# One query projection with an exchange on VectorE in the first attention, a narrower mask, and routing between the shared expert's halves

**Trace summary.** How to read it: one execution, slowest core, us unless ns; L and a number is a source line. 1 busy time by engine, 2 the same in 40 slices (tenths; PEclk the granted TensorE clock), 3 DMA queues, 4 the chain that set the end, 5 groups by cost and what they waited for, 6 DMA issues and landing times. The chain is left out here.

```text
span 4099.6 us, 60124 instructions
## 1 busy us (share of the span) xinstructions
PE 3473.8 (85%) x19008; PEld 2389.6 (58%) x19008; DVE 2691.3 (66%) x4048; ACT 2064.1 (50%) x4736; POOL 1933.5 (47%) x1912
## 2 busy tenths in 40 slices
PE   1969988887998788888888988888887888989868
PEld 1646575556665466666666666666665655555544
DVE  6342244444223799999999999999998344444441
ACT  0232222223123777777777777777774334444422
POOL 0023200000131799998999999898996000000035
PEclk9679989999998899999999999999999989999965
DMA  3048720001384000000000000000000000000035
GB/s 94 2 178 317 251 76 1 1 1 38 135 314 155 1 1 1 2 1 2 1 13 1 3 1 1 2 1 2 1 1 1 27 10 1 1 1 1 2 100 174
DMA packets 66605, 196.75 MB, mean 48 GB/s; under 512 B 12608, under 2 KB 37176, under 8 KB 55768
## 3 DMA queue, kind: packets, MB, share of 16 engines
q1 hardware_dynamic: 54936, 161.64, 11.5%
q0 software_dynamic: 11328, 30.95, 2.3%
HBM read 166.56 MB, written 25.99 MB: 47 GB/s over the span
## 5 line engine op out<-in xcount | busy, mean ns | idle before, releaser
L1898 DVE TENSOR_TENSOR_SCAN ssm_hs<-ssm_da,ssm_pb 128x512 f32<-128x512 f32 x1024 | 1236.6, 1208 | 3.6 <-ACT ssm_da L1737 3.6
L1437 POOL TENSOR_TENSOR ssm_hc<-ssm_hs,ssm_cb 128x1024 f32<-128x1024 f32 x512 | 1206.5, 2356 | 0.0
L1534 PE MATMUL ssm_py<-ssm_hc,ident 128*128 128x256 f32 x4096 | 1060.9, 381 | 4.1 <-POOL ssm_hc L1437 4.1
L1737 ACT ACTIVATE ssm_da<-ssm_dt,ssm_an 128x255 f32<-128x255 f32 x2048 | 871.6, 503 | 133.8 <-POOL ssm_dtu L1385 89.8
L1534 PEld LDWEIGHTS ssm_py<-ssm_hc,ident 128*128 128x128 f32 x4096 | 705.3, 191 | 80.7 <-POOL ssm_hc L1437 6.7
L1881 DVE TENSOR_TENSOR ssm_pb<-ssm_pb,ssm_dtu 128x512 f32<-128x512 f32 x1024 | 690.8, 675 | 28.8 <-PE ssm_pb L1520 26.7
L1520 PE MATMUL ssm_pb<-ssm_bst,ssm_eyeb 96*128 96x256 bf16 x2048 | 403.5, 279 | 208.8 <-DVE ssm_hs L1898 193.6
L1520 PEld LDWEIGHTS ssm_pb<-ssm_bst,ssm_eyeb 96*128 96x128 bf16 x2048 | 147.9, 98 | 484.3 <-DVE ssm_hs L1898 412.5
L1127 DVE TENSOR_REDUCE duo_mxr<-duo_ring 128x4 f32<-128x1024 f32 x128 | 156.6, 1224 | 211.7 <-PE duo_ring L858 199.5
L2367 PE MATMUL moe_pu<-moe_up,moe_xt 128*128 128x512 f32 x568 | 268.7, 596 | 1.8 <-ACT moe_xt L2493 1.8
L2239 POOL DMA_INDIRECT moe_xr<-moe_x_dram,moe_rowx x71 | 68.7, 968 | 364.1 <-PE ln_ps L2356 207.6
(11 more groups left out here) (590 smaller groups left out, 5964.0 us busy)
## 6 DMA issues: line engine op xcount, KB each, us to landing
moe_up<-in_moe_up SPq DMA_DIRECT2D x72, 1024.0 KB, 7.4
moe_down<-in_moe_down SPq DMA_DIRECT2D x72, 512.0 KB, 4.8
sw_wt<-in_sw_w SPq DMA_DIRECT2D x47, 192.5 KB, 2.8
moe_x_dram<-moe_tok SPq DMA_DIRECT2D x32, 128.0 KB
moe_yg<-moe_y_dram SPq DMA_DIRECT2D x16, 256.0 KB, 3.2
tok_w<-in_wd SPq DMA_DIRECT2D x4, 576.0 KB, 12.9
out<-h SPq DMA_DIRECT2D x1, 2056.0 KB, 6.3
tok_pix<-in_img SPq DMA_DIRECT2D x1, 2048.0 KB, 8.9
```

Source lines behind the costliest of these rows:

```text
L1437: nc.gpsimd.tensor_tensor(hc[:, n % 2, part_], hs[:, n % 2, part_], cb[:, q * NQ_ + 4 * half:q * NQ_ + 4 * half + 4, :], ALU.mult).then_in ...
L1534: ins = nc.tensor.matmul(py[:, j % 2, 0:L], k.ident[:], hc[:, n % 2, st, :], start=False, stop=(q == QN - 1 and st == NQ_ - 1))
L1737: ins = nc.scalar.activation(da[:, n % 2, 2 * m + o, 1:L], dt2[:, v, j, 1:L], ACT.Exp, scale=a_n[:, d, j, st:st + 1])
L1898: nc.vector.tensor_tensor_scan(two(hs[:, n % 2, 2 * m:2 * m + 2, :]), two(da[:, n % 2, 2 * m:2 * m + 2, :]), two(pb[:, p % 4]), 0.0, ALU.m ...
```

**Timings so far.**

- median of 3 runs: 4078.6 us
- profiled execution: 4101.34 us, its span 4099.6 us
- TensorE matmuls busy: 3473.8 us, 85%
- VectorE busy: 2691.3 us, 66%
- ScalarE busy: 2064.1 us, 50%
- first attention, 540 to 955 us: TensorE 364.39 busy of 415, VectorE 183.92, ScalarE 101.52, granted clock 0.91
- shared expert with the routing, 950 to 1090 us: TensorE 115.50 busy of 140, VectorE 48.40, ScalarE 38.97, granted clock 0.93

**Computes.**

```python
# second mixer: causal attention, 16 heads of 16, queries and keys with half a head rotated
q_lat = (x @ Wq_down).reshape(b, t, H, L)          # k_lat, v_lat alike; L = 64
q_c = einsum('bthl,ld->bhtd', q_lat, Wq_up_c)      # 8 of 16 dimensions, not rotated
q_e = einsum('bthl,ld->bhtd', q_lat, Wq_up_e)      # 8 of 16 dimensions
# rope: rot = stack((-x2, x1)) of neighbouring pairs; x * cos + rot * sin
q = concatenate([q_c, rope(q_e)], -1)
scores = einsum('bhqd,bhkd->bhqk', q, k) * scale
att = softmax(where(causal, scores, -inf));  y = (att @ v) @ Wc
# its feed-forward part: 16 experts, one for each token, and a shared expert for all
logits = x @ w_router.T;  scores = sigmoid(logits) * one_hot(top1)
masked_inputs = scores.T[:, :, None] * x[None]
expert_out = (up * silu(gate)) @ down_proj          # of masked_inputs, by expert
out = silu(x @ w_gate.T) * (x @ w_up.T) @ w_down.T + expert_out.sum(0)
```

**Change tried.** In the attention with rotation (`lat`) the second set of query weights goes, and with it half of the query's matmuls. VectorE multiplies the projection by the cosine table, writes a copy with neighbouring rows exchanged (a shuffle inside groups of 32), and then releases the slot; two more operations join them and raise a signal of their own. The mask is added behind the scores instead of ahead of them, and only to the two blocks on the diagonal. The last query's normalisation and turn go to the end of the fourth unit. The mask tiles are built behind the fold of the weights. In the feed-forward part with a shared expert, the scaling of tokens on ScalarE and the routing on VectorE are cut into pieces that stand between hidden quarters of images 0 and 2 and 3; the inversion of the routing follows image 4 instead of image 3.

```diff
-        wq, wk = sb("wq", [P, QS, C, G * P]), sb("wk", [P, A, C, G * P])
+        wq, wk = sb("wq", [P, C, G * P]), sb("wk", [P, A, C, G * P])
-        maskb, eyeb = sb("maskb", [P, 2, 3 * P], BF16), sb("eyeb", [P, P], BF16)
+        maskb, eyeb = sb("maskb", [P, 2, 2 * P], BF16), sb("eyeb", [P, P], BF16)
+        def query_set(eng, u):
+            if rope:
+                eng.wait_ge(s["turned_in"], u + 1)
+            else:
+                read_out(eng, "q", u)
+        partner = [n ^ 1 if 8 <= n < 24 else n for n in range(32)]
 # fold of the weights, tensor
-                    for m, (at, wide) in enumerate(((0, 128), (128, 64), (192, 2 * DH))):
+                    for m, (at, wide) in enumerate(((0, 64), (64, 64), (128, 2 * DH))):
 # project_query
-                    for r in range(QS):
-                        for c in range(C):
-                            ins = nc.tensor.matmul(dst[:, r, 0:T], wq[:, r, c, cols], k.x[:, c, i, :], start=(c == 0), stop=(c == C - 1))
+                    for c in range(C):
+                        ins = nc.tensor.matmul(dst[:, 0, 0:T], wq[:, c, cols], k.x[:, c, i, :], start=(c == 0), stop=(c == C - 1))
 # scores
+                def on_diagonal(scores_):
+                    return scores_[:, 0:SW].rearrange("p (t k) -> p t k", k=P)[:, 0:3:2, :]
-                    if causal:
-                        for o in range(2):
-                            if row:
-                                nc.tensor.matmul(dst1[:, o, 0:SW], eyeb[:], maskb[:, 0, :], start=True, stop=False)
-                            if col:
-                                nc.tensor.matmul(dst2[:, o, 0:SW], eyeb[:], maskb[:, 1, :], start=True, stop=False)
...
+                    if causal:
+                        for o in range(2):
+                            if row:
+                                ins1 = nc.tensor.matmul(on_diagonal(dst1[:, o, :]), eyeb[:], maskb[:, 0, :], start=False, stop=True)
+                            if col:
+                                ins2 = nc.tensor.matmul(on_diagonal(dst2[:, o, :]), eyeb[:], maskb[:, 1, :], start=False, stop=True)
 # order of a unit, tensor
-                    if 0 <= u < U and g == 3:
-                        last_turn(i)
                     if u >= G and g == 0:
                         last_out(i - 1)
...
+                    if 0 <= u < U and g == 3:
+                        last_turn(i)
 # take_projections, vector
-                    nc.vector.tensor_tensor(t1[:], src[:, 1, 0:T], rp[:, 1, :], ALU.mult)
-                    link(nc.vector.tensor_tensor(q[:, b, :], src[:, 0, 0:T], rp[:, 0, :], ALU.mult))
-                    released(nc.vector.tensor_tensor(q[:, b, :], q[:, b, :], t1[:], ALU.add), "q", u)
+                    nc.vector.tensor_tensor(q[:, b, :], src[:, 0, 0:T], rp[:, 0, :], ALU.mult)
+                    released(nc.vector.stream_shuffle(t1[:], src[:, 0, 0:T], partner), "q", u)
+                    read_out(dve, "q", u)
+                    link(nc.vector.tensor_tensor(t1[:], t1[:], rp[:, 1, :], ALU.mult))
+                    nc.vector.tensor_tensor(q[:, b, :], q[:, b, :], t1[:], ALU.add).then_inc(s["turned_in"], 1)
 # order of a unit, vector
-                    if 0 <= u < U and g == 3:
-                        last_query_norm(i)
...
-                    if 0 <= u < U and g == 3:
-                        take_turned(i)
...
                     if 0 <= u + 1 < U:
                         lower_query(u + 1)
+                    if 0 <= u < U and g == 3:
+                        last_query_norm(i)
                     if 1 <= u <= U:
                         scale_values(u - 1)
+                    if 0 <= u < U and g == 3:
+                        take_turned(i)
 # feed-forward part, tensor
-                        if i == 3:
+                        if i == 4:
                             invert()
 # feed-forward part, scalar
-                if top == "sigmoid1":
+                def scale_tokens(chunks):
                     act.wait_ge(s["gate_set"], 1)
                     act.wait_ge(s["tok_out"], NCK)
-                    for m in range(NCK):
+                    for m in chunks:
...
                         nc.scalar.activation(sg[:, n % 2, :], pu[:, n % 2, 1, 0:T], ACT.Silu).then_inc(s["sh_act"], 1)
+                        if n < J:
+                            scale_tokens(range(NCK)[5 * n:5 * n + 5])
 # feed-forward part, vector (the routing's operations are the same, now in seven functions)
+                    shared_image(0)
+                    shared_image(1)
+                    shared_hidden(2 * J)
+                    count_experts()
+                    shared_hidden(2 * J + 1)
+                    first_blocks()
+                    shared_hidden(2 * J + 2)
+                    rank_tokens()
+                    shared_hidden(2 * J + 3)
+                    place_tokens()
+                    shared_add(2)
+                    shared_hidden(3 * J)
+                    split_places()
+                    shared_hidden(3 * J + 1)
+                    mark_blocks()
+                    shared_hidden(3 * J + 2)
+                    mark_rows()
+                    shared_hidden(3 * J + 3)
+                    shared_add(3)
+                    shared_image(4)
+                    take_rows_of_slots()
+                    for i in range(5, B):
+                        shared_image(i)
```

More of the change, by code:

```diff
@@ L616, in attention_slots @@
             use("lq", i)
-        if 0 <= u < U and g == 3:
-            use("lt", i)
         if u >= G and g == 0:
@@ L627, in attention_slots @@
                 use("lk", u + 1)
+        if 0 <= u < U and g == 3:
+            use("lt", i)
     return n
@@ L637, in section_attention @@
     A = 2 if w_k2 is not None else 1
-    QS = 2 if rope else 1
     MR = 24 if rope else 16
@@ L668, in section_attention @@
         po = k.ln_ps
-        names = "w_in fq_in fk_in fv_in done built masked xl_in vl_in kb_in mp_in spread_in log_in inv_in av_done os_in og_in nlq_in pn_in".split()
+        names = "w_in fq_in fk_in fv_in turned_in done built masked xl_in vl_in kb_in mp_in spread_in log_in inv_in av_done os_in og_in nlq_in pn_in".split()
         s = {n: signal(nc, k.sems, tag + "_" + n) for n in names}
@@ L688, in section_attention @@
             fd = sb("fd", [P, 3, HEADS // 2, D])
-            fu = sb("fu", [P, 2 * (64 + 32 + DH)])
+            fu = sb("fu", [P, 2 * (32 + 32 + DH)])
         n_in = 3 + (0 if fold else 3 + (A - 1)) + (1 if rope else 0) + (1 if alpha is not None else 0)
@@ L703, in _ @@
                 else:
-                    ld(wq[:, 0], w_q)
+                    ld(wq[:], w_q)
                     ld(wk[:, 0], w_k)
@@ L742, in last_columns @@
                             read_out(pool, "lk", u - 2 * G)
-                    read_out(pool, "q", u)
+                    query_set(pool, u)
                     read_out(pool, "k", u)
@@ L794, in _ @@
                 pe.wait_ge(k.ln_free, B + 1)
-                pe.wait_ge(s["masked"], 1)
                 if fold:
@@ L799, in _ @@
                             read_out(pe, "fold", m, c)
+                pe.wait_ge(s["masked"], 1)
                 pe.wait_ge(s["built"], 1)
@@ L832, in scores @@
                     if row:
-                        read_out(pe, "q", u + 1)
+                        query_set(pe, u + 1)
                         read_out(pe, "k", u + 1)
@@ L851, in scores @@
                                 at, w = (t * P, (t + 1) * P) if causal else (t * 256, 256)
-                                ins1 = nc.tensor.matmul(dst1[:, o, at:at + w], q[r, b1, t * P:t * P + P], kk[r, b1, a, 0:w], start=not causal, stop=not causal or t == 1)
+                                ins1 = nc.tensor.matmul(dst1[:, o, at:at + w], q[r, b1, t * P:t * P + P], kk[r, b1, a, 0:w], start=not causal or t == 0, stop=not causal)
                         for o in range(2):
@@ L857, in scores @@
                                 at, q0 = (t * 256, t * P) if causal else (t * 256, 0)
-                                ins2 = nc.tensor.matmul(dst2[:, o, at:at + 256 - q0], kk[r, b2, a, t * P:t * P + P], q[r, b2, q0:256], start=not causal, stop=not causal or t == 1)
+                                ins2 = nc.tensor.matmul(dst2[:, o, at:at + 256 - q0], kk[r, b2, a, t * P:t * P + P], q[r, b2, q0:256], start=not causal or t == 0, stop=not causal)
+                    if causal:
[4 more added lines that the diff above has]
+                                ins2 = nc.tensor.matmul(on_diagonal(dst2[:, o, :]), eyeb[:], maskb[:, 1, :], start=False, stop=True)
                     if row:
@@ L1081, in _ @@
                 ln_vector(dve, small_tiles)
[L1082 to L1088, removed]
                 dve.wait_ge(s["built"], 1)
@@ L1095, in _ @@
                             if m == 0:
[L1096 to L1099, removed]
+                                ins = nc.vector.tensor_copy(wq[:, c, :], src[:, 0, :])
                             elif m == 1:
@@ L1104, in _ @@
```

(76 more changed lines are left out.)

**Effect.** The edit saved 2.6% of the run time.

The changed kernel took 3982.4 us (median of 4 runs, 3968.33 to 3991.69), beside 4076.4 us for the kernel before (4 runs, 4064.55 to 4095.49). The ratio, taken over the runs, is 0.9743, 95% interval 0.9707 to 0.978: 105 us less, give or take 15. For the experiments the microseconds are those of the ratio, and the differences of their medians lie up to 5 us off. The forecast was 3990 us, with a range of 3960 to 4025.

A forecast was written before the change was run, and what follows sets the result against it. TensorE was taken to bound the first attention and the shared expert; 26 + 14 + 4 + 11 + 17 + 15 + 7 = 94 us, taken as 88 for exposed DVE and ScalarE latencies: 3990 us, range 3960 to 4025.

The forecast's parts named there:

- Half of the query matmuls: First attention: the query projection issues half its weight loads, 0.8 us of 1.60 for each of 32 units, 26 us.
- nothing is added on the path: First attention: the exchange adds a DVE pass of about 0.43 us and a link, but no time on the path.
- The mask: First attention: cutting 256 mask matmuls from 384 columns to 256 saves a third, 14 us.
- The fold: Fold of the attention's weights: the smaller fold gives about 4 us.
- The turn of the last query: First attention: TensorE's wait of about 2.3 us an image falls to about 0.9, 8 x 1.4 = 11 us.
- The clock: Half-clock stretches behind TensorE's waits go: 17 us in the first attention, 7 us in the shared expert.
- The shared expert: Two TensorE waits of 18.8 us mostly hide, 4 us left: 15 us, plus 7 from the slow clock behind them.
- The late inversion: Routing: the later inversion still leaves three images, about 30 us, before the experts need their rows.

**Why the prediction was right in its time, and where its terms were off.**

The change made the kernel 94 us faster by the medians and 105 by the ratio (0.9743, 0.9707 to 0.978); 94 us had been summed and 88 forecast. The main cause is work taken out of TensorE's queue in the first attention: with the single query projection, the narrow mask and the smaller fold alone the kernel was 62 us faster (0.9848, 0.9776 to 0.992), with the feed-forward part alone 26 us, with the move of the last query's turn alone 24 us. In the measure that leaves the clock out (time of a run times its mean granted clock) these are 52, 8 and 8 us, together 68 of the 70 that the whole change has. At the old mean clock of 0.933 these 70 us are 75 us of time, and the other 19 to 30 us came from a higher granted clock.

- **Half of the query matmuls, 26 us forecast.** Right in size. 52 us less 20 for the mask and 4 for the fold (28.8 us at 0.70 against 20.9 at 0.76) leave 28. Doing the removed matmuls again in the changed kernel cost 20 us in the same measure, and the other 8 fit the earlier release of the query's slot, for which the scores had waited 0.54 us in 22 units: with the query projected twice and the narrow mask in both kernels, the next scores started 2.88 us after the first query matmul with the exchange on VectorE and 3.30 us after it without, 0.42 us in each of those 22 units. The forecast that nothing is added on the path missed a wait: the key projection's weight load now waits 14.6 us in all for the row maxima. It cost only some 0.2 us of each 0.54.
- **The mask, 14 us forecast.** It gave 20 us alone. The narrower matmuls gave the forecast part, 0.2 us a call; in calls with a query projection behind them another 0.19 us came with the mask's place behind the scores (3.05 instead of 3.44 us).
- **The fold, 4 us forecast.** 4 us at equal clock, 8 us on the clock it had.
- **The turn of the last query, 11 us forecast. This step failed.** It counted the wait that ended last (2.3 us of it in each image, and in eight images where the trace has seven such waits) as if nothing stood behind it. With the turn out of the way the transposes of the maxima came up, and waited for the row maxima: their wait rose from 2.5 to 12.7 us while the turn's fell from 16.3 to 4.8. Directly the move gave nothing in the first attention: 365.7 us at 0.930 and, with the turn moved alone, 342.9 at 0.995 are 340 and 341 us at full clock. What covered the mistake is the second attention, which the same move reaches and the prediction left out. Its turn's wait of 22.9 us fell to 0.4 and that for the maxima rose from 4.9 to 13.6, so at equal clock it is 10 to 13 us shorter. In time it took 541.0 us in the changed kernel's trace, but 549.0 in the two others with the moved turn, at a clock of 0.91, and 551.4 or 551.5 in the five without it.
- **The clock, 17 + 7 us forecast, 19 to 30 measured in the whole.** In the first attention the clock fell to 0.50 for some 5 us behind each of seven turns in the trace before, and the stage had 0.93; with the turn moved alone, or with useless matmuls in its wait, it had 1.00 and was 23 and 17 us shorter in the trace. The stretch behind the attention gave 5 and 4 us of that back, at 0.88 and 0.92 instead of 0.95. The Trainium skill says of TensorE's clock (TensorE: Matmul & The Clock Gate, section "What's actually happening") that the default state is throttled and activity releases it. The traces agree: in the first attention of the kernel before, the stretches at 0.50 stood behind waits of TensorE, and they went when useless matmuls filled these waits. But the kernel with the filled wait was not faster as a whole (1.0004, 0.9973 to 1.0036), so the size of this part is taken from the mean clock of whole runs and not from one trace, and its division among the stages is open.
- **The shared expert, 15 + 7 us forecast.** Right as one term: 21 us in the stage with the feed-forward part alone, 26 +/- 15 in the whole. In time at full clock it is 8 us, as much of the waits had passed at half clock. TensorE's two waits, one for ScalarE's scaling in one piece and one for the routing in one piece, went from 18.8 to 2.2 us. The late inversion cost nothing that can be seen.

So the sum held in part by luck, as errors stood against each other. Work and waits were forecast at 26 + 14 + 4 + 11 + 15 = 70 us, and 70 us at full clock were measured, but of other parts: the turn was put 11 us too high and the shared expert 7, while a stage of 10 us was left out, the mask was put 6 us too low and the query 2. The clock was forecast at 24 us and gave 19 to 30.

**What to carry to other kernels.**

Before a wait is counted as a gain, look at what the engine does next and whether that would be ready: the wait for the last query's weights hid one of nearly the same length for the row maxima. Ask of every edit in a shared function where else it is called. Compare two kernels by time times granted clock as well as by time; where the two disagree, part of the difference is the clock's. A stage that gains clock in one trace may give it back in the next stage, so look there too.

**What the runs showed of the hardware.**

- A section that no kernel here changes, ahead of the fold, took 525.3 to 555.4 us in eight traces, and its mean clock 0.94 to 0.88: the longer, the lower. The execution with 527.9 us there was 22 us below its kernel's median, the one with 555.4 us 20 us above. Much of the scatter of 13 us between runs of one kernel is probably of that kind; no kernel has two traces that would show it.
- The same wait of 2.2 to 2.3 us was followed by half clock in all seven images of the stretch in the kernel before, and in four of seven where the single query projection and the narrow mask had made the images shorter (the turn left in its old place). In the changed kernel, where the wait is 0.7 us, it was still so in two of seven. Whether a wait costs the clock depends on more than its length.
- Where a projection follows, moving the bf16 mask from ahead of the fp32 scores to behind them saved about as much (0.19 us a call) as narrowing its four matmuls from 384 to 256 columns (0.2 us).
